# Context product behind the three projection blocks, and linear layer and scores in widths of 256 columns

### What is the reference?

```python
temper = float(np.sqrt(H))                    # B, S, H, L = 32, 256, 384, 2
adj_tri = jnp.triu(adj, k=1)
diag_mask = jnp.triu(adj, k=0) - adj_tri
h = hidden_state
for l in range(L):
    m_left = jnp.einsum('bsh,oh->bso', h, W_left[l])
    m_right = jnp.einsum('bsh,oh->bso', h, W_right[l])
    u_left = jnp.einsum('bih,bjh->bij', h, m_left) / temper
    u_right = jnp.einsum('bih,bjh->bij', h, m_right) / temper
    u = u_left * adj_tri + u_left * diag_mask + u_right * jnp.swapaxes(adj_tri, 1, 2)
    delta_exp_u = jnp.exp(u) * adj
    attention = delta_exp_u / (jnp.sum(delta_exp_u, axis=2, keepdims=True) + 1e-10)
    h_lin = jnp.einsum('bsh,oh->bso', h, W_lin[l]) + b_lin[l]
    ctx = jnp.matmul(attention, h_lin)
    h = jax.nn.relu(_layer_norm(ctx, ln_a[l], ln_b[l]))
return _layernorm(x + h)                      # eps=1e-05, per row of 384
```

### What was edited?

The context product of the slot before goes behind projection block 2. The linear layer is computed 256 columns wide; its last 128 columns and the first 128 score columns of the same row half form one product 256 columns wide, whose moving operand is two blocks of 128 columns in a joint tile of weights and projections; the other 256 score columns are a third product. The masked scores are now read across two neighbouring banks, and projection blocks 0 and 1 of the next slot wait for the masking as well as for the bias. The first matmul of projection block 0 and of the linear layer is some columns wider. The copy of the high part of the weighed exponentials goes from VectorE to ScalarE, the order of the work on ScalarE, VectorE, GpSimd and the store queue is changed to suit, and the end of the program takes the context product row block by row block behind 16 transposes. The weights of the right projection lose a tile of their own for one low block. The diff, cut:

```diff
@@ -75,10 +75,13 @@
     HL = H + 2
     WARM_UP = 16
     WARM_MORE = 3
-    WARM_LAST = 6
+    WARM_LAST = 16
     TILE = 32
     QUARTERS = P // TILE
     LINE = 64
+    FURTHER = 2
+    FURTHER_LIN = ((0, 2), (4, 6))
+    ROW = L * H + 2 * S
     DDOF = (H / (H - 1.0)) ** 0.5
     with ExitStack() as ctx:
...
@@ -106,17 +109,19 @@
                     view = view[(slice(None),) * (d + 2) + (slice(0, used) if used > 1 else 0,)]
                 return view
-            return {part: one(part, start) for part, start in zip(("hi", "lo"), starts)}
-        wr = placed("wr", (LINE // 4, 3 * LINE // 4), (L, NH * H), (NH, H), (NH, P), (P, 1))
-        wl = placed("wl", (LINE // 4, LINE // 4), (L, NH * H), (NH, H), (NH, P), (P, 1))
-        wt = placed("wt", (0, 0), (L, NH * H), (NH, H), (H, 1))
-        ht = placed("ht", (0, 0), (HALVES, NH * S), (NH, S), (S, 1))
-        g = placed("g", (LINE // 4, LINE // 4), (NH, 2 * S), (2 * S, 1))
-        hl = placed("hl", (0, 0), (NS, 7 * LINE), (HL, 1))
-        pt = placed("pt", (3 * LINE // 4, 3 * LINE // 4), (NS, S), (S, 1))
-        wr_lo_last = sb("wr_lo_last", [P, L * NH * P + LINE], F32R)[:, LINE // 4:LINE // 4 + L * NH * P].rearrange(
-            "p (l k r) -> p l k r", l=L, k=NH)
+            return {"hi": one("hi"), "lo": one("lo")}
+        wr = placed("wr", LINE // 4, (L, NH * H), (NH, H), (NH, P), (P, 1))
+        wl = placed("wl", LINE // 4, (L, NH * H), (NH, H), (NH, P), (P, 1))
+        ht = placed("ht", 0, (HALVES, NH * S), (NH, S), (S, 1))
+        wt_g = {part: sb(f"wt_g_{part}", [P, NH * ROW + S + LINE], F32R)[:, 3 * LINE // 4:3 * LINE // 4 + NH * ROW + S]
+                for part in ("hi", "lo")}
+        wt_g_rows = {part: flat[:, 0:NH * ROW].rearrange("p (k r) -> p k r", k=NH) for part, flat in wt_g.items()}
+        wt = {part: rows[:, :, 0:L * H].rearrange("p k (l h) -> p l k h", l=L) for part, rows in wt_g_rows.items()}
+        g = {part: rows[:, :, L * H:ROW] for part, rows in wt_g_rows.items()}
+        hl = placed("hl", 0, (NS, 7 * LINE), (HL, 1))
+        pt = placed("pt", 3 * LINE // 4, (NS, S), (S, 1))
         w_stage = sb("w_stage", [P, 3, NH, H])
         b_row = sb("b_row", [P, L, H])
         a_row = sb("a_row", [P, H])
...
@@ -159,11 +164,14 @@
         squares = sb("squares", [P, STREAMS, NS])
         unused = sb("unused", [P, H])
-        proj = [bank(f"proj{c}", [P, 2 * S]) for c in range(NH)]
-        score = [bank(f"score{j}", [P, 2 * S]) for j in range(NS)]
+        both = bank("both", [P, NS, 4 * S])
+        proj = [both[:, c, 0:2 * S] for c in range(NS)] + [bank("proj2", [P, 2 * S])]
+        score = [both[:, j, 2 * S:3 * S] for j in range(NS)]
+        score_row = [both[:, j, 3 * P:3 * P + SCORES] for j in range(NS)]
         ctx_ps = bank("ctx_ps", [P, NS, 2 * S])
         spare = bank("spare", [P, 2 * S])
-        first_bank = [score[0][:, 0:S], score[1][:, 0:S], ctx_ps[:, 0, 0:S]]
+        first_bank = [score[0], score[1], ctx_ps[:, 0, 0:S]]
         lin_bank = [[spare[:, 0:H], ctx_ps[:, 0, 0:H], ctx_ps[:, 1, 0:H]], [spare[:, 0:H]] * NH]
         block_loaded = [[sem(f"block{n}{c}_loaded") for c in range(NH)] for n in ("right", "left")]
...
@@ -416,20 +418,26 @@
                                                    w_stage[:, 2, o, k * P:(k + 1) * P], ident[:, :])
                     last.then_inc(wt_done, 1)
+            def turned(h, s):
+                return h[:, s.half].rearrange("p k s -> p (k s)")
             def project(s, c):
                 if c < NS:
                     pe.wait_ge(hl_full_ready, s.done(NS, c + 1 - NS))
+                    pe.wait_ge(masked_ready, s.done(NS, c + 1 - NS))
                 if c == 0 and not is_first(s):
                     pe.wait_ge(ht_hi_ready, s.done(NH, NH))
                     pe.wait_ge(ht_lo_ready, s.done(NH, NH))
-                for side in range(2):
+                for w, side in ((wr, 0), (wl, 1)):
                     if c == 0 and s.first_quad and s.phase == STREAMS:
                         pe.wait_ge(w_hi_ready, (2 + side + 1) * NH)
                         pe.wait_ge(w_lo_ready, (2 + side + 1) * NH)
                     if is_first(s):
                         pe.wait_ge(w_hi_ready, 2 * c + side + 1)
                     at = side * S
                     steps = [(k, a, b) for k in range(NH) for a, b in PASSES]
                     if is_first(s) and c == 0:
                         steps = [(k, a, b) for a, b in PASSES for k in range(NH)]
...
@@ -438,30 +446,47 @@
                             pe.wait_ge(ht_hi_ready if b == "hi" else ht_lo_ready, k + 1)
                         if is_first(s) and a == "lo":
                             pe.wait_ge(w_lo_ready, 2 * c + side + 1)
-                        last = nc.tensor.matmul(proj[c][:, at:at + S], w_columns(side, a, s.layer, c)[:, k],
-                                                ht[b][:, s.half, k, :],
+                        if step == 0 and side == 0 and not is_first(s):
+                            wide = S + FURTHER if c == 0 else S
+                        else:
+                            wide = S
+                        last = nc.tensor.matmul(proj[c][:, at:at + wide], w[a][:, s.layer, k, c, :],
+                                                turned(ht[b], s)[:, k * S:k * S + wide],
                                                 start=(step == 0), stop=(step == len(steps) - 1))
                 last.then_inc(g_done, 1)
             def linear(s, i):
                 pe.wait_ge(g_lo_ready, s.done(NH, i + 1))
                 if i == 0 and s.first_quad and s.stream == 0:
                     pe.wait_ge(wt_lo_ready, NH * (s.layer + 1))
                 for k in range(NH):
                     for a, b in PASSES:
-                        last = nc.tensor.matmul(proj[i][:, 0:H], ht[a][:, s.half, k, i * P:(i + 1) * P],
-                                                wt[b][:, s.layer, k, :],
+                        wide = S + FURTHER_LIN[s.layer][s.half] if i == 0 and k == 0 and a == b else S
+                        nc.tensor.matmul(proj[i][:, 0:wide], ht[a][:, s.half, k, i * P:(i + 1) * P],
+                                         wt[b][:, s.layer, k, 0:wide],
+                                         start=(k == 0 and a == b), stop=(k == NH - 1 and b == "lo"))
+            def third_columns(s, part, k, j):
+                at = k * ROW + s.layer * H + S
+                step = k * ROW + L * H + j * P - at
+                return wt_g[part][:, at:at + 2 * step].rearrange("p (n r) -> p n r", n=2)[:, :, 0:P]
+            def scores(s, j):
+                pe.wait_ge(g_lo_ready, s.done(NH, NH))
+                for k in range(NH):
+                    for a, b in PASSES:
+                        last = nc.tensor.matmul(proj[j][:, S:2 * S].rearrange("p (n r) -> p n r", n=2),
+                                                ht[a][:, s.half, k, j * P:(j + 1) * P], third_columns(s, b, k, j),
                                                 start=(k == 0 and a == b), stop=(k == NH - 1 and b == "lo"))
                 last.then_inc(hl_done, 1)
-            def scores(s, j):
-                if j == 0:
-                    pe.wait_ge(g_lo_ready, s.done(NH, NH))
-                pe.wait_ge(masked_ready, s.done(NS, j + 1 - NS))
                 for k in range(NH):
                     for a, b in PASSES:
-                        last = nc.tensor.matmul(score[j][:, 0:SCORES], ht[a][:, s.half, k, j * P:(j + 1) * P],
-                                                g[b][:, k, j * P:j * P + SCORES],
+                        last = nc.tensor.matmul(score[j], ht[a][:, s.half, k, j * P:(j + 1) * P],
+                                                g[b][:, k, (j + 1) * P:(j + 3) * P],
                                                 start=(k == 0 and a == b), stop=(k == NH - 1 and b == "lo"))
                 last.then_inc(score_done, 1)
...
@@ -496,18 +521,14 @@
                 project(s, 1)
                 if is_first(s):
                     transpose_lin(0, range(NH))
-                else:
+                project(s, 2)
+                if not is_first(s):
                     context(prev)
-                project(s, 2)
                 linear(s, 0)
                 if s.first_quad and 1 <= s.phase <= NH:
                     transpose_lin(1, (s.phase - 1,))
-                if is_last(s):
-                    scores(s, 0)
-                    linear(s, 1)
-                else:
-                    linear(s, 1)
-                    scores(s, 0)
+                linear(s, 1)
+                scores(s, 0)
                 scores(s, 1)
             def first():
...
@@ -526,21 +547,19 @@
             def last():
-                context_bank_free(LAST)
-                pe.wait_ge(p_lo_ready, LAST.done(NS, 1))
-                for i in range(NS):
-                    for a, b in PASSES:
-                        context_pass(LAST, i, 0, a, b)
                 for _ in range(WARM_LAST):
```

(147 more changed lines are left out.)

6 lines of the change are left out of this document (removed).

### What does the profiler show before the change?

One profiled execution on the slowest core, in us unless ns is written; L12 is line 12 of the kernel. 1 busy time (PEld: TensorE's weight loads), 2 busy tenths in 40 slices (PEclk: granted clock), 3 DMA queues, 4 the chain that ended last, 5 costly groups with the idle time before them and its releaser, 6 DMA issues.

```text
span 949.4 us, 18869 instructions
## 1 busy us (share of the span) xinstructions
PE 935.5 (99%) x6577; PEld 933.7 (98%) x6577; DVE 793.5 (84%) x1880; ACT 522.8 (55%) x1089; POOL 393.3 (41%) x423
## 2 busy tenths in 40 slices
PE   9999999999999999999999999999999999999994
PEld 9999999999999999999999999999999999999994
DVE  5887998779987799868998789977899778997787
ACT  4555654555546555465554565554655556555564
POOL 2223464235632355323563245522555315642252
PEclk9999999999999999999999999999999999999998
DMA  8753344233452335523444324533255232553101
GB/s 180 194 115 73 73 101 128 51 73 73 106 137 48 62 78 110 131 55 52 102 109 108 68 40 106 145 68 67 40 112 150 73 67 49 110 143 73 36 19 50
DMA packets 305454, 84.86 MB, mean 89 GB/s; under 512 B 268240, under 2 KB 305360, under 8 KB 305360
## 3 DMA queue, kind: packets, MB, share of 16 engines
q1 hardware_dynamic: 304016, 82.87, 38.6%
q10 hardware_dynamic: 1344, 0.79, 0.3%
HBM read 58.46 MB, written 25.17 MB: 88 GB/s over the span
## 4 chain that ended last, share of the span: by engine, by line
PE 98%; issue 1%; DVE 1%; POOL 0%; ACT 0%; POOLq 0%; DVEq 0%; ACTq 0%
PE proj L441 41%; PE score L463 21%; PE proj L452 21%; PE ctx_ps L483 14%; PE spare L516 0%; PE ctx_ps L490 0%; PE spare L415 0%; POOL out_inv L1014 0%; DVE stats L826 0%; POOL zy L1038 0%; POOL hl_lo L1019 0%; DVE zy L900 0%; PE score L520 0%; DVE zy L837 0%; POOLq L84 0%
## 5 line engine op out<-in xcount | busy, mean ns | idle before, releaser
L592 ACT CAST g_hi<-proj 128x512 fp32r<-128x512 f32 x192 | 112.7, 587 | 158.3 <-PE proj L441 158.3
L1019 POOL TENSOR_TENSOR hl_lo<-hl_full,hl_hi 128x384 fp32r<-128x384 f32 x127 | 152.1, 1210 | 100.0 <-ACT hl_hi L597 100.0
L441 PE MATMUL proj<-ht_hi,wr_hi 128*128 128x256 f32 x576 | 159.6, 278 | 0.0
L441 PE MATMUL proj<-ht_lo,wr_hi 128*128 128x256 f32 x576 | 159.1, 277 | 0.0
L441 PE MATMUL proj<-ht_lo,wl_hi 128*128 128x256 f32 x576 | 158.8, 276 | 0.0
L441 PE MATMUL proj<-ht_hi,wl_lo 128*128 128x256 f32 x576 | 158.7, 276 | 0.0
L441 PE MATMUL proj<-ht_hi,wl_hi 128*128 128x256 f32 x576 | 158.7, 276 | 0.0
L780 DVE TENSOR_TENSOR g_lo<-proj,g_hi 128x512 fp32r<-128x512 f32 x192 | 129.8, 676 | 17.7 <-ACT g_hi L592 14.7
L463 PE MATMUL score<-g_lo,ht_hi 128*128 128x384 f32 x384 | 129.3, 337 | 0.0
L463 PE MATMUL score<-g_hi,ht_hi 128*128 128x384 f32 x384 | 129.1, 336 | 0.0
L452 PE MATMUL proj<-wt_hi,ht_hi 128*128 128x384 f32 x384 | 128.8, 335 | 0.0
(11 more groups left out here) (114 smaller groups left out, 2408.3 us busy)
## 6 DMA issues: line engine op xcount, KB each, us to landing
x_res<-in_x SPq DMA_DIRECT2D x32, 384.0 KB, 3.8
z_rows<-zy SPq DMA_DIRECT2D x32, 384.0 KB, 2.4
tiles<-z_rows SPq DMA_DIRECT2D x128, 96.0 KB, 3.0
tiles<-in_x SPq DMA_DIRECT2D x124, 96.0 KB, 3.2
out<-zy SPq DMA_DIRECT2D x31, 384.0 KB, 2.7
adj_tiles<-in_adj SPq DMA_DIRECT2D x128, 64.0 KB, 2.6
adj_stage<-in_adj SPq DMA_DIRECT2D x32, 256.0 KB, 3.1
w_stage<-in_L_gnn_W_lin SPq DMA_DIRECT2D x2, 576.0 KB, 6.0
```

The lines of the kernel that those rows point to most:

```text
L441: last = nc.tensor.matmul(proj[c][:, at:at + S], w_columns(side, a, s.layer, c)[:, k], ht[b][:, s.half, k, :], start=(step == 0), stop=(st ...
L592: nc.scalar.copy(g["hi"][:, c, :], proj[c][:, :]).then_inc(g_hi_ready, 1)
L1019: nc.gpsimd.tensor_tensor(hl["lo"][:, i, 0:H], hl_full[:, i, :], hl["hi"][:, i, 0:H].bitcast(F32), ALU.subtract).then_inc(hl_lo_ready, 1)
```

### How fast was the old version?

| what | value |
|---|---|
| median of three runs | 951.61 us |
| profiled execution, its time | 951.15 us |
| profiled execution, its span | 949.4 us |
| TensorE matmul busy | 935.5 us (99%) |
| VectorE busy | 793.5 us (84%) |
| ScalarE busy | 522.8 us (55%) |
| GpSimd busy | 393.3 us (41%) |
| chain that ended last, TensorE's share | 98% |
| granted TensorE clock, mean | 0.996 |

### Did it help?

The edit hardly moved the run time (+0.45%).

The changed kernel takes 956.22 us (median of four runs, 955.61 to 956.34) against 951.86 us for the kernel before in the same comparison: ratio 1.0045, 95% interval 1.003 to 1.006. It is slower by 4.4 us, a difference under 2% but clear of the spread between runs, and it lies outside the range of 940.0 to 950.5 us. The profiled execution's span is 953.9 us.

The account below looks back on a forecast made before the run. The prediction took the kernel to be bound by the pace of TensorE, whose chain fills 98%, so that matmul cost by width counts. Its terms summed as 951.6 - 7.7 + 0.3 = 944.2 us, range 940.0 to 950.5 us.

Parts of the forecast that it names:

- the range of 940.0 to 950.5 us: Whole kernel: the range given around the predicted 944.2 us, with chances 0.84 faster, 0.08 the same, 0.08 slower.
- The saving by width: Linear layer and scores: three 256-column matmuls (340.0 ns) replace two of 384 (346.7), 18 pairs a slot, saving 7.7 us.
- TensorE would stand for the bias and the mask of the slot before: Each slot: VectorE reaches bias and mask late, TensorE stands 0.2 us, 12.8 in all, giving 957 us; chance of slower 0.08.
- a moving operand (the one that is streamed through) in two blocks of 128 columns costs more: 18 such matmuls a slot cost 16 cycles more each, taking back 7.7 us: about 951.9 us; chance of the same 0.08.
- The loads of weights stayed hidden: Linear layer and scores: weight loads rise from 36 to 54, at the projections' pace, and were expected to stay hidden.
- The reordering: Slots: removes no TensorE work, gives exponentials 2.04 us more; block 0's wait for bias and mask fits with about 1 us left.
- The end: Last score matmul to last context matmul: changes little, 0.3 us more allowed since both halves' low parts follow the last mask.
- the sum of 944.2 us: Whole kernel: the predicted time, 951.6 less 7.7 for the width plus 0.3 for the end.

### Why was the prediction wrong?

**The main cause.** Matmuls 256 columns wide have no single price in this kernel. They run at 113.3 or at 117.8 ns, and the change put linear layer and scores of all even slots and the projections of slots 5 and 7 of each quad (eight slots, counted from 0) on the worse side. What switches them in the changed kernel is the number of further columns (columns that are computed and overwritten later) in the first matmul of the linear layer. With 2 and 6 in the even slots, in place of 0 and 4, and nothing else touched, the kernel took 945.17 us in place of 956.22, and every slot past the first quad came to 14.36 us in place of 14.58, 14.36 and 14.61. The kernel before took 951.8 us. The number has no fixed meaning: with no further columns anywhere the kernel took 962.55 us, with the projections at 117.8 ns and linear layer and scores at 113.3. Why columns and placement act on the pace stays open.

**The saving by width: right as a mechanism, wrong as a forecast for this kernel.** The prediction took 113.3 ns for 256 columns and 173.3 ns for 384, and so 7.7 us less for three matmuls in place of two. With the better pace in every stage a slot takes 14.357 us on average against 14.473 before, 0.116 us or 7.4 us over 64 slots. The step that failed is the pace itself: "256 columns cost 113.3 ns" was read from projections that stood at one placement with one sequence ahead of them, and was taken for all 108 matmuls of 256 columns in a slot as if width alone set it. The term that was left out measured 11 us: (14.53 - 14.36) x 64. It is larger than the saving.

By that formula, as an estimate, three matmuls of 256 columns cost 2.5 ns more than two of 384. The measurement decides otherwise: 340.0 ns against 346.7 at the better pace; at the worse one it is 353.4 ns, 6.7 ns more than the two of 384.

**The clue that was passed over.** The change widened one matmul by 2 columns and another by 0, 2, 4 or 6, in columns that are thrown away. The prediction gave them no price and no purpose. Work whose result is thrown away can only act on time, and here it decided the sign. The moved weight tile was such a place too: in the kernel before, with this tile placed as in the change, projection blocks 0 and 1 rose from 4.08 to 4.24 us with 0 or 6 further columns and not with 2 or 4.

**The rivals that were named.** That TensorE would stand for the bias and the mask of the slot before, and lose 12.8 us, didn't come: between the first slots and the end it waits for no engine. That a moving operand (the one that is streamed through) in two blocks of 128 columns costs more didn't come either: nine of these matmuls take 1.02 or 1.06 us, as do the nine with a plain operand beside them in the same slot. The loads of weights stayed hidden as forecast: at the better pace the stages of linear layer and scores hold 113.3 ns with a load for each matmul. At the worse pace that isn't shown: the moved weight tile is read in the loads of the projections, and its place alone took them from 4.08 to 4.24 us in the kernel before.

**The reordering.** That the context product behind projection block 2 costs nothing in the slots was right: the kernel with 2 and 6 further columns keeps that order and takes 14.36 us a slot. With the context product put back between blocks 1 and 2, and the other engines left in the order of the change, the kernel took 985.31 us, and TensorE waits for VectorE in half the slots. The slots in which it doesn't wait took 14.39 us at the better pace. So the orders of the other engines belong to the new place.

**The end.** For the end 0.3 us more had been allowed, 1.0 us was measured, so this term was 0.7 us too small: from the last score matmul to the last context matmul 5.48 us in place of 4.45. TensorE waits 1.61 us there for the high part of the exponentials. VectorE now weighs the first half only at 939.54 us, behind the mask of the second half and the low part of the linear layer, 2.58 us after the last score matmul started; before, it weighed it 0.66 us ahead of that matmul, and TensorE waited 1.57 us for the low part of the linear layer. With the sum of 944.2 us and 0.7 us more for the end, the forecast would have been 944.9 us, and the kernel with the better pace in all slots past the first quad took 945.17.

### What carries over to other kernels?

The cost of a matmul read from one stage holds for its width, its placement and what runs ahead of it; where another stage is to take over that price, a range of some per cent belongs on it (here 4%), and when TensorE is busy for 99% this range is larger than most changes. After such a change, divide the length of each stage by its matmuls, slot by slot: two paces for equal instructions show at once, while the busy share stays at 99% throughout. If some slots have the better pace, try the same number of columns at the head of the others before the change is thrown away. And a line of a diff whose result is never used is there for its timing, and has to be priced.

### What did the runs show that was not expected?

- Equal matmuls of 256 columns come at 113.3 ns or at 117.8 ns (272 and 283 cycles at a granted clock of 0.996 of full speed), for a whole stage at a time. The pace is switched by 2 further columns in one matmul at the head of the stage: with 2 further columns in the first projection matmul, 0 and 4 gave the worse pace and 2 and 6 the better one for linear layer and scores. With none there all four gave the better one, and the projections had the worse. With the context product ahead of projection block 2, 4 gave the better pace too. At the projections of the kernel before with the moved weight tile, 0 and 6 gave the worse, 2 and 4 the better.
- With 4 further columns in the linear layer of every slot the projections of the next slot kept the worse pace as well (14.83 us a slot), so the pace can pass from stage to stage. Three transposes in the middle of the linear layer switched it in the first quad of the changed kernel: in slot 1 from 114.4 to 117.8 ns, in slot 2 from 118.9 to 113.3.
- At 384 columns only 173.3 ns was seen, in the kernel before, in its copy with further columns and in that with the moved tile. The context product behind projections at the worse pace took 2.10 to 2.12 us in place of 2.08.
- The Trainium skill, page "SBUF — State Buffer", section "Who interferes with whom", gives TensorE two independent read ports, one for the moving operand and one for the loads of weights. Whether two reads meet was not measured here. What the runs show is that moving one weight tile, which the loads read, changes the pace of matmuls by 4% (36 of them from 4.08 to 4.24 us). Why a placement and a few columns act together stays open.
